# Inverse norms of the second layer's keys and queries: a GpSimd power against ScalarE's logarithm and exponential with a Newton step

## The diff under test

The power on GpSimd is replaced in `inverse_norms`. ScalarE computes Ln and then Exp of the 16 sums (`guessed_norms`), with a scale that makes the result about 0.794 of the inverse square root; GpSimd refines it with four small operations. In ScalarE's list the piece for the keys stands between the first four and the last four exponentials of `d_exps(h(0), 0)`, the one for the queries just ahead of `d_exps(h(0), 1)`. The tables of ScalarE are loaded by hand: one that has logarithm and exponential at the start and again before the second layer, and the one with Gelu before each of the two expert stages.

```diff
+        GUESS = 0.5 ** (1 / 3)
+        r_error, newton_top = sb("r_error", 128, HEADS), sb("newton_top", 128, 1)
...
+            nc.gpsimd.memset(newton_top[:], 1.5 / GUESS)
...
             def inverse_norms(s, w):
 
-                pool.wait_ge(norm2_ready[w], s.times(1, 1))
                 at = NORMS[w]
-                nc.gpsimd.tensor_tensor(r_norm[:, at], norm2[:, at], minus_half[:, at], ALU.pow).then_inc(r_norm_ready[w], 1)
+                n = "kq".index(w)
+                pool.wait_ge(r_guess_ready, s.times(2, n + 1))
+                nc.gpsimd.tensor_tensor(r_error[:], norm2[:, at], r_norm[:, at], ALU.mult).then_inc(r_error_ready, 1)
+                pool.wait_ge(r_error_ready, s.times(6, 3 * n + 1))
+                nc.gpsimd.tensor_tensor(r_error[:], r_error[:], r_norm[:, at], ALU.mult).then_inc(r_error_ready, 1)
+                pool.wait_ge(r_error_ready, s.times(6, 3 * n + 2))
+                nc.gpsimd.tensor_tensor(r_error[:], newton_top[:].broadcast_to([128, HEADS]), r_error[:], ALU.subtract)\
+                    .then_inc(r_error_ready, 1)
+                pool.wait_ge(r_error_ready, s.times(6, 3 * n + 3))
+                nc.gpsimd.tensor_tensor(r_norm[:, at], r_norm[:, at], r_error[:], ALU.mult).then_inc(r_norm_ready[w], 1)
...
+            nc.scalar.preload_act_table_set("natural_log_exp_and_others")
             copy(SETUP, "wvT", 0, c_wvT[:], lambda b: b[:, 0:XH])
...
+            nc.scalar.preload_act_table_set("gelu_and_others")
             for e in range(E):
...
+            nc.scalar.preload_act_table_set("natural_log_exp_and_others")
             nc.scalar.activation(null_k2[:], null_k[:], ACT.Square, accum_out=null_n2[:]).then_inc(dve_setup, 1)
...
+            def guessed_norms(s, w):
+                at = NORMS[w]
+                n = "kq".index(w)
+                act.wait_ge(norm2_ready[w], s.times(1, 1))
+                if s.start > 0:
+                    for half in range(2):
+                        act.wait_ge(unit_ready[2 * n + half], s.times(1))
+                nc.scalar.activation(r_norm[:, at], norm2[:, at], ACT.Ln, scale=GUESS ** -2).then_inc(log_ready, 1)
+                act.wait_ge(log_ready, s.times(2, n + 1))
+                nc.scalar.activation(r_norm[:, at], r_norm[:, at], ACT.Exp, scale=-0.5).then_inc(r_guess_ready, 1)
...
                 d_exps(h(0), 0, first_four)
+                guessed_norms(h(1), "k")
                 d_exps(h(0), 0, last_four)
...
                 x_queries(h(-1))
+                guessed_norms(h(1), "q")
                 d_exps(h(0), 1, first_four)
                 d_exps(h(0), 1, last_four)
...
             nc.scalar.activation(best_two[:, 1, :], best_two[:, 1, :], ACT.Exp).then_inc(scores_exp[1], 1)
+            nc.scalar.preload_act_table_set("gelu_and_others")
```

More of the change, by code:

```diff
@@ L402, in build @@
         norm2_ready, r_norm_ready = ({w: sem(f"{name}_{w}") for w in "kq"} for name in ("norm2_ready", "r_norm_ready"))
+        log_ready, r_guess_ready, r_error_ready = sem("log_ready"), sem("r_guess_ready"), sem("r_error_ready")
         d_neg_top_ready = [sem(f"d_neg_top_ready{n}") for n in range(4)]
@@ L1036, in x5_turned @@
                 copy(DQ, "x5T", s, x2T[:, 0, :], lambda b: b[:, 0:T])
+            guessed_norms = staged(guessed_norms)
             d_exps, x_turned, normed_turned, raw, q_turned = map(staged, (d_exps, x_turned, normed_turned, raw, q_turned))
```

## What the kernel has to compute

```python
def _l2norm(t):
    n = jnp.sqrt(jnp.sum(t * t, axis=-1, keepdims=True))
    return t / jnp.maximum(n, 1e-12)
...
q = (xn @ Wq).reshape(b, n, h, dh).transpose(0, 2, 1, 3)     # h = 16 heads of dh = 64
...
q = _l2norm(q) * q_scale
k = _l2norm(k) * k_scale
sim = jnp.einsum('bhid,bhjd->bhij', q, k) * SCALE
...
attn = jax.nn.softmax(sim, axis=-1)
```

## The kernel as it stood

| | |
|---|---|
| time, median of 3 runs | 2033.36 us (2031.88 to 2033.55) |
| profiled execution: its time, its span | 2030.1 us, 2028.3 us |
| busy in the span | PE 1647.5 us (81%), VectorE 1557.1 (77%), ScalarE 1237.8 (61%), GpSimd 1197.8 (59%) |
| busy in 715 to 1690 us (975 us) | PE 820.65 us, VectorE 846.57, ScalarE 737.30, GpSimd 658.21 |
| granted TensorE clock, 715 to 1690 us | 0.93 of full speed |
| ScalarE loads of function tables | 4 in the program, 1.283 us each, none inside the 32 steps |

### Profiler output for the unedited kernel

The page is one execution under the profiler, slowest core; times in us unless marked ns, Lnnn a source line. Parts: engine busy times, 40 slices in busy tenths (PEclk is TensorE's granted clock), DMA queues, the critical chain, the costliest instruction groups (busy, mean ns, idle before and its releaser), DMA issues.

```text
span 2028.3 us, 47737 instructions
## 1 busy us (share of the span) xinstructions
PE 1647.5 (81%) x13589; PEld 1258.1 (62%) x13590; DVE 1557.1 (77%) x4805; ACT 1237.8 (61%) x4663; POOL 1197.8 (59%) x1953
## 2 busy tenths in 40 slices
PE   3899999999983868888888888888888888589980
PEld 2677777777772735666666666566666666456660
DVE  1488888888886258898988998888899888556667
ACT  2566776666761347777877777777777786322220
POOL 2356666666664165676676776767667654246661
PEclk9999999999996878999999998998998998689995
DMA  3500000000001140000000000000000000011114
GB/s 120 135 8 15 15 15 15 14 13 12 15 12 42 35 138 7 13 10 15 14 10 14 10 14 14 9 14 13 11 14 9 14 9 4 21 45 49 50 44 124
DMA packets 76615, 58.56 MB, mean 29 GB/s; under 512 B 20928, under 2 KB 68192, under 8 KB 76256
## 3 DMA queue, kind: packets, MB, share of 16 engines
q1 hardware_dynamic: 55280, 33.11, 6.0%
q0 software_dynamic: 8448, 17.35, 3.7%
q10 hardware_dynamic: 12784, 6.94, 1.2%
HBM read 35.83 MB, written 19.44 MB: 27 GB/s over the span
## 4 chain that ended last, share of the span: by engine, by line
DVE 31%; PE 20%; issue 20%; POOL 15%; ACT 9%; SPq 1%; ACTq 1%; DMA 1%; POOLq 0%; DVEq 0%
PE bank L1822 5%; ACT probs L976 5%; POOL r_norm L719 5%; PE bank L2231 3%; PE bank L2243 3%; DVE neg_top L1120 3%; POOL picked L711 2%; ACT o L1028 2%; DVE pT L1103 2%; PE bank L1883 2%; POOL lists L759 2%; DVE x L1389 2%; DVE neg_top L1493 1%; DVE cosine L1173 1%; DVE probs L1486 1%
## 5 line engine op out<-in xcount | busy, mean ns | idle before, releaser
L976 ACT ACTIVATE probs<-probs,neg_top 128x130 f32<-128x130 f32 (+1 forms) x1024 | 397.5, 393 | 33.4 <-DVE neg_top L1480 20.7
L1822 PE MATMUL bank<-ident,probs 128*128 128x128 f32 x1624 | 276.4, 303 | 132.9 <-POOL probs L733 38.8
L1822 PEld LDWEIGHTS bank<-ident,probs 128*128 128x128 f32 x1624 | 202.6, 155 | 203.5 <-issue 65.2
L719 POOL TENSOR_TENSOR r_norm<-norm,minus_half 128x16 f32<-128x16 f32 x64 | 187.2, 2925 | 134.6 <-DVE norm L1426 131.5
L976 ACT ACTIVATION_READ_ACCUMULATOR probs<-probs,neg_top 128x1 f32 x1024 | 195.6, 191 | 0.0
L1103 DVE COPY pT<-bank 128x512 f32<-128x512 f32 (+2 forms) x272 | 154.7, 569 | 41.9 <-PE bank L1822 41.8
L649 POOL TENSOR_TENSOR probs<-probs,inv_sum 128x512 f32<-128x512 f32 x128 | 132.8, 1038 | 82.7 <-DVE inv_sum L1129 82.7
L871 ACT ACTIVATE probs<-bank,neg_top 128x128 f32<-128x128 f32 x512 | 178.4, 367 | 0.4 <-DVE neg_top L1120 0.4
L859 ACT ACTIVATE pT<-bank 128x512 f32<-128x512 f32 x192 | 114.5, 597 | 86.1 <-PE bank L1822 86.1
L733 POOL TENSOR_TENSOR probs<-probs,inv_sum 128x512 f32<-128x512 f32 x128 | 131.7, 1049 | 59.5 <-DVE inv_sum L1505 59.5
L2043 PE MATMUL bank<-d_wkv,xT 128*128 128x512 f32 x256 | 163.1, 726 | 0.7 <-ACT xT L859 0.7
(11 more groups left out here) (344 smaller groups left out, 4991.9 us busy)
## 6 DMA issues: line engine op xcount, KB each, us to landing
f_w<-in_L_ffn_W SPq DMA_DIRECT2D x32, 256.0 KB, 5.9
probs<-lists SPq DMA_DIRECT2D x72, 64.5 KB, 1.8
f_w<-results_of ACTq DMA_DIRECT2D x16, 256.0 KB, 3.8
ctx_in<-in_ctx SPq DMA_DIRECT2D x64, 48.0 KB, 1.8
xin<-in_x SPq DMA_DIRECT2D x32, 64.0 KB
rows_in<-t_b SPq DMA_DIRECT2D x1, 2048.0 KB, 12.8
xin<-X SPq DMA_DIRECT2D x32, 64.0 KB
t_b<-in_L_ffn_b SPq DMA_DIRECT2D x1, 2048.0 KB, 11.4
```

Of the source, the lines that this page charges most:

```text
L719: nc.gpsimd.tensor_tensor(r_norm[:, at], norm2[:, at], minus_half[:, at], ALU.pow).then_inc(r_norm_ready[w], 1)
L976: done = nc.scalar.activation(probs[:, unit % 2, k, first:], sims[:, unit % 2, k, first:], ACT.Exp, bias=neg_top[:, unit, k:k + 1], accum_ ...
L1822: return nc.tensor.transpose(out, src, ident[0:k, 0:k])
```

## Measured

Change in run time: +1.1%.

| | before | after |
|---|---|---|
| median | 2032.62 us (2030.36 to 2033.55, 4 runs) | 2054.61 us (2051.62 to 2056.02, 4 runs) |
| ratio | | 1.0108, 95% interval 1.009 to 1.0125 |
| span of the profiled execution | 2028.3 us | 2049.8 us |
| busy in the span, VectorE / ScalarE / GpSimd | 1557.1 / 1237.8 / 1197.8 us | 1558.7 / 1262.7 / 1068.0 us |
| granted TensorE clock of the span | 0.919 | 0.914 |

The kernel became 1.1% slower. GpSimd has 130 us less work, ScalarE 25 us more.

What follows compares the result with a forecast made beforehand. VectorE, with least room and already waiting for ScalarE's exponentials, was taken as the bound; +0.3 (keys) and +0.45 us (queries) over 32 steps make 24 us, cut to +19: 2052 us, range 2022 to 2068.

Steps and rivals of the forecast that it cites:

- The keys, forecast +0.3 us a step: First unit: ScalarE's new pair delays the last four exponentials, so VectorE's normalisation moves from 1271.80 to about 1272.1, +0.3 us.
- The queries, forecast +0.45 us: Second unit: the pair stands ahead of exponentials VectorE awaits with only 0.25 us idle, not slack; +0.45 us a step.
- Some of it should drain into waits for other engines: Over the 32 steps: part of the summed 24 us disappears into other engines' waits, leaving +19.
- 24 us cut to 19: Whole stage: 32 x 0.75 = 24 us of added delay, reduced to +19 for what drains into waits.
- The four table loads stay four: ScalarE's activation tables: the number of loads does not change, four before and after.
- The other side: Keys' sums reach ScalarE without a wait, most of the 0.77 us wait goes; about 2015 us, chance of faster 0.2.

## Afterwards

### Why the prediction was right, and which of its terms were not

**The main cause.** The change puts a logarithm and an exponential, the pair, into ScalarE's list twice a step, each time ahead of softmax exponentials that VectorE already waits for. VectorE's waits for the exponentials grew from 37.7 to 78.0 us over the stage. With both powers left on GpSimd and the two pairs merely added to ScalarE in the same places, a step took 32.43 us, as in the changed kernel, against 31.38 before, and the ratio was 1.0131 (1.0111 to 1.0152) against 1.0108 (1.009 to 1.0125) for the change itself: the additions to ScalarE are enough for the whole loss. The forecast, 2052 us and slower, named this cause; 2054.61 us was measured.

**The keys, forecast +0.3 us a step: held.** The steps of that chain were forecast as inversion of the sums about 1.1 us later, variance 1.1 us later, normalisation 0.3 us later. Measured from the moment at which the keys' sums of squares are complete: the inversion 1.01 us later (1.07 to 2.08 us), the variance 1.02 us later (2.18 to 3.20 us), the normalisation 0.30 us later (3.92 to 4.22 us). The new ScalarE work took 0.22 and 0.21 us behind a wait of 0.54 us for the sums. With the keys alone changed the kernel lost 10.1 us. The Trainium skill, "ScalarE: Activation LUTs", "What ACT_TABLE_LOAD costs", gives an activation with immediate scale and bias 186 ns + 0.833 ns an element; for 16 elements that is an estimate of 199 ns, and the trace has 216 ns as the median of both operations.

**The queries, forecast +0.45 us: mis-sized.** The first exponential came 0.32 us later (1.44 to 1.76 us behind the first query copy). From the start of the logarithm to that exponential it is 0.38 us, and the logarithm already starts while the last query copy runs. With the queries alone changed the kernel lost 8.5 us.

**"Some of it should drain into waits for other engines", 24 us cut to 19: a term was missing here.** The two direct delays are 0.30 and 0.32 us, 0.62 us together, but the step grew by 1.05 us. The clock of TensorE has a part in the difference. In the middle of the stage it falls once in every step from 2.4 to 1.2 GHz, where TensorE has short gaps (none over 1.14 us around the fall that was looked at), in some steps for 3.4 us and in others for 6.8; the latter are the long ones. Before they were one step in five, after every second one. Between the falls the clock was at 2.4 GHz for 27.3 us each time, in both kernels, so the mean step comes out as 30.7 us plus 3.4 us times the share of long steps, 31.4 and 32.4 us. The longer mean step and the larger share of long steps are one fact seen twice, and not two costs to be added. Like beside like, the long step grew by about 0.5 us (32.45 to 32.97) and the step right behind it by 0.4 us (31.48 to 31.88). That is less than the 0.62 us of direct delay, so some of it may well have drained away as forecast; what lifts the mean growth to 1.05 us is that the long steps became more frequent. The forecast had no term for this.

**The sum came close in part by luck.** The forecast counted 24 us, cut to 19. The stage grew by 26.5 us between the first and the last keys' sums (960.9 to 987.4 us), but the first keys' sums of the profiled run came 5.4 us earlier in the span (714.55 to 709.19), which the forecast did not have either. In the kernel with nothing but the tables by hand they came at 710.17, in the one with both pairs and both powers at 712.80. There is one profile of each, and no run shows what sets this start.

**"The four table loads stay four": wrong, without effect.** The changed kernel has six loads of 1.283 us. Ahead of each Gelu stage the load by hand is followed by a second one, at 633.95 and 635.24 us in the first case, and then ScalarE sits idle for 23.58 us. One load of the kernel before stood at 732.4 us, in the first of the 32 steps, and not outside them as the table of the profile before has it. With only the tables by hand the ratio was 0.9989 (0.9979 to 0.9999). The Trainium skill, "ScalarE: Activation LUTs", "Table sets: the hidden batching unit", has logarithm and exponential in one set; the trace agrees, no load lies inside the 32 steps of the changed kernel.

**The other side, forecast at about 2015 us if ScalarE did not wait: the mechanism is real.** Moving the keys' pair by one line, behind the last four exponentials, gave 2005.07 us against 2027.59 of the kernel before on that chip (ratio 0.9878, 0.9861 to 0.9894). ScalarE no longer waits for the sums, the pair lies in time that it would have been idle, and the normalisation starts 3.49 us after the sums instead of 3.92. That is 0.43 us a step; the step fell by 0.66 us, to 30.72 us, and no step in the middle of the stage had the long fall of the clock.

**What stays open.** The clock was not switched in any run, so it is not shown whether the clock sets the step or the step the clock. With the keys' pair moved and the queries' pair left out, the step stayed at 30.72 us (ratio 0.9882), although the same pair cost 8.5 us on top of the kernel before. Both kernels have the pattern of 27.3 us at 2.4 GHz and 3.4 us at 1.2 GHz in turn, 30.7 us in all, and in each of them the step right behind a late one took some 30.4 us (behind one of 31.1), after which 30.72 us came back. That fits a loop that is held to the pattern of the clock and has room left, but it is argued and not shown. What decides between 3.4 and 6.8 us at the low clock the runs do not settle. For the same reason equal steps are weak evidence that two kernels cost the same: a small gain of GpSimd can be hidden in them. Inside the step there is better evidence: with both powers kept, the normalisation started 4.20 us after the keys' sums, and 4.22 us in the changed kernel.

### What to carry to other kernels

When work is taken off one engine and given to another, find out first who waits for the receiving engine: here 0.43 us of new ScalarE work, behind a wait of 0.54 us, held up four exponentials that VectorE was waiting for, and 130 us less on GpSimd bought nothing. The place in an in-order list is part of the cost: one line moved, with the same instructions, took the ratio from 1.0108 to 0.9878. Forecast a pipelined loop by its step and read the granted clock for each step, as steps at 0.94 and at 0.89 can alternate. If each step holds one fall of the clock, as here, the mean step moves with the share of the long falls, and a delay can count for more than its own length (0.62 us became 1.05) or for nothing (the queries' pair at a step of 30.72 us).

### What was not expected of the hardware

- The fall of TensorE's clock to 1.2 GHz, once a step, had only two lengths, about 3.4 and 6.8 us, with 27.3 us at 2.4 GHz between one and the next. A step with the longer fall took 1.1 us more than its neighbour (32.97 against 31.88 us). Long steps came one in five, one in three, one in two or not at all, at mean steps of 31.38, 31.86, 32.43 and 30.72 us.
- Two kernels that differ by a pair of ScalarE operations, and by how GpSimd gets the queries' norms, had the same step of 30.72 us.
- A GpSimd power of 128x16 took 2.92 us in the median, and four dependent multiplications and subtractions of the same size 1.11 us from the first start to the last end (1211.59 to 1212.70), hand-overs included.
